# Attention and expert kernel: probabilities turned by a transposing DMA in place of TensorE

## The diff under test

The probabilities of a unit are split into two fp16 parts in SBUF, before they are turned: ScalarE copies the high part, VectorE subtracts it to give the low part, and one transposing DMA issued by SyncE turns both (128 x 1024) into `PT`, from which TensorE multiplies with the values. The two banks of the transposes become a second bank each for content and position scores. The score writes and reads move from SyncE's queue to ScalarE's, the reads at fixed steps; expert loads stay with SyncE between the transposing DMAs. TensorE's loop starts with the next unit's scores instead of ending with them. The order of loading and waiting at the end is adapted.

```diff
-    WRING, RING = 3, 3
-    PTR = 3
+    WRING, RING = 2, 3
+    PTR, PSR = 4, 3
-    LT, LH, LL, LV = 2, 2, 3, 4
+    LH, LL, LV = 1, 1, 4
+    READ_AT = {5: 0, 10: 1, 14: 2, 20: 3, 28: 4, 35: 5, 42: 6, 50: 7}
+    LOAD_AT = {7: 3, 15: 4, 22: 5, 28: 6, 34: 7}
-        PTh = sb("PTh", [P, PTR, S], F16)
-        PTl = sb("PTl", [P, PTR, S], F16)
+        parts = sb("parts", [P, PSR, 2 * S], F16)
+        PT = sb("PT", [P, PTR, 2 * T, P], F16)
...
-        ac_ps, y_ps, bd_ps, tp_ps, x1_ps, x3_ps, pv_ps = bank[0], bank[1], bank[2], bank[3:5], bank[5], bank[6], bank[7]
+        ac_ps, y_ps, bd_ps, x1_ps, x3_ps, pv_ps = bank[0:2], bank[2], bank[3:5], bank[5], bank[6], bank[7]
...
         def scores_bank(b):
-            return y_ps if b == 1 else bd_ps
+            return bd_ps[b % 2]
+        def content_bank(k):
+            return ac_ps[k % 2]
...
+            def turn_parts(k):
+                ge(sp, "lo_made", k + 1)
+                ge(sp, "pv_mm", k - PTR + 1)
+                sp.dma_start_transpose(out=PT[:, k % PTR, :, :], in_=parts[:, k % PSR, :]).then_inc(s_turned[k % PTR], 16)
...
+            for step in range(0, LAST + 1):
+                for k in due(step, LL, UNITS + 1):
+                    turn_parts(k)
+                if step in LOAD_AT:
+                    load_expert(LOAD_AT[step])
...
-            def evac_high(k):
-                ge(act, "turned_mm", k + 1)
-                ge(act, "pv_mm", k - PTR + 1)
-                act.activation(PTh[:, k % PTR, :], turned_bank(k)[:, :], ACT.Copy).then_inc(s["hi_made"], 1)
+            def high_part(k):
+                ge(act, "exp_done", k + 1)
+                if k >= PSR:
+                    ge(act, s_turned[(k - PSR) % PTR], 16 * ((k - PSR) // PTR + 1))
+                act.activation(parts[:, k % PSR, 0:S], scores_of(k), ACT.Copy).then_inc(s["hi_made"], 1)
...
+                if t == T - 1:
+                    write_scores(d)
...
-                ge(pe, "scored", k)
+                ge(pe, "scored", k - 1)
...
-                for c in range(T):
-                    mm = pe.transpose(turned_bank(k)[:, c * P:(c + 1) * P], scores_of(k)[:, c * P:(c + 1) * P], idf)
-                mm.then_inc(s["turned_mm"], 1)
...
             def weighted_v(k):
-                ge(pe, "hi_made", k + 1)
-                ge(pe, "lo_made", k + 1)
+                ge(pe, s_turned[k % PTR], 16 * (k // PTR + 1))
...
-            def evac_low(k):
+            def low_part(k):
                 ge(dve, "hi_made", k + 1)
-                ge(dve, "pv_mm", k - PTR + 1)
-                V.tensor_tensor(PTl[:, k % PTR, :], turned_bank(k)[:, :], PTh[:, k % PTR, :],
+                V.tensor_tensor(parts[:, k % PSR, S:2 * S], scores_of(k), parts[:, k % PSR, 0:S],
                                 ALU.subtract).then_inc(s["lo_made"], 1)
```

More of the change, by code:

```diff
@@ L174, in build @@
         bank = [ctx.enter_context(nc.psum_tensor(f"bank{i}", [P, 512], F32)) for i in range(8)]
-        ac_ps, y_ps, bd_ps, tp_ps, x1_ps, x3_ps, pv_ps = bank[0], bank[1], bank[2], bank[3:5], bank[5], bank[6], bank[7]
-        turn_ps, heads_ps = (ac_ps, bd_ps, tp_ps[0], tp_ps[1]), (x3_ps, pv_ps, y_ps, x1_ps)
-        x1T_ps, x2T_ps, lg_ps, v_ps = bd_ps, y_ps, y_ps, pv_ps
+        ac_ps, y_ps, bd_ps, x1_ps, x3_ps, pv_ps = bank[0:2], bank[2], bank[3:5], bank[5], bank[6], bank[7]
+        turn_ps, heads_ps = (ac_ps[0], bd_ps[0], ac_ps[1], bd_ps[1]), (x3_ps, pv_ps, y_ps, x1_ps)
+        x1T_ps, x2T_ps, lg_ps, v_ps = bd_ps[0], y_ps, y_ps, pv_ps
         p_ps = {2: y_ps, 3: y_ps}
-        q_ps = (tp_ps[0], y_ps, tp_ps[1], y_ps)
+        q_ps = (bd_ps[1], y_ps, ac_ps[1], y_ps)
         k_ps = (pv_ps, y_ps, y_ps, y_ps)
@@ L187, in build @@
             lg_mm lg_copied lg_max lg_off lg_exp route_step cw_made
-            bd_mm bd_out ac_mm scored exp_done turned_mm hi_made lo_made pv_mm
+            bd_mm bd_out ac_mm scored exp_done hi_made lo_made pv_mm
             angle_mm angle_cos angle_sin angle_sum angle_hi angle_lo diag_mm diag_low diag_placed
@@ L196, in build @@
         s_read = [sem(f"scores_read{r}") for r in range(RING)]
+        s_turned = [sem(f"parts_turned{r}") for r in range(PTR)]
         s_out = sem("out_written")
@@ L205, in scores_bank @@
         def scores_bank(b):
-            return y_ps if b == 1 else bd_ps
-        def turned_bank(k):
-            return tp_ps[k % 2] if k < UNITS - 3 else (x3_ps, bd_ps, ac_ps)[k - UNITS + 3]
+            return bd_ps[b % 2]
+        def content_bank(k):
+            return ac_ps[k % 2]
         def down_tiles(e, half):
@@ L483, in evac_scores, with write_scores, read_scores @@
                 act.activation(bdw[:, d % WRING, t, 1:S + 1], scores_bank(b)[:, :], ACT.Copy).then_inc(s["bd_out"], 1)
+                if t == T - 1:
+                    write_scores(d)
+            def write_scores(d):
+                act.wait_ge(s["bd_out"], T * (d + 1))
+                if d == 0:
+                    act.wait_ge(s["pad_set"], 1)
+                act.dma_start(scratch[d].rearrange("(p w) -> p w", p=P),
+                              bdw[:, d % WRING, :, :].rearrange("p t s -> p (t s)")).then_inc(s_written[d % WRING], 16)
+            def read_scores(d):
+                ge(act, s_written[d % WRING], 16 * (d // WRING + 1))
+                if d >= RING:
+                    ge(act, "lo_made", first_unit[NT + d - RING] + T)
+                act.dma_start(bdr[:, d % RING, :, :].rearrange("p t s -> p (t s)"),
+                              scratch[d, S:S * (S + 1)].rearrange("(p w) -> p w", p=P)).then_inc(s_read[d % RING], 16)
             def turn_high(p):
@@ L544, in _ @@
             for step in range(0, LAST + 1):
+                for k in due(step, LH, UNITS + 1):
+                    high_part(k)
                 for kind, j in pieces.get(step - 1, []):
@@ L549, in _ @@
                     evac_scores(evac_at[step])
+                if step in READ_AT:
+                    read_scores(READ_AT[step])
                 if step < UNITS:
@@ L571, in _ @@
                         copy_linear(j)
-                for k in due(step, LH, UNITS):
-                    evac_high(k)
                 for kind, what in pieces.get(step - 1, []):
@@ L599, in position_scores @@
                     ge(pe, "slot_qv", slots_made("qv", n))
-                ge(pe, "bd_out", b if b > 2 else b - 1)
+                ge(pe, "bd_out", b - 1)
                 r = slice(SLOT * g, SLOT * (g + 1))
@@ L644, in content_scores @@
                     ge(pe, "slot_qu", slots_made("qu", n))
-                ge(pe, "scored", k)
+                ge(pe, "scored", k - 1)
+                if k == 1:
+                    pe.wait_ge(s["slot_qu"], slots_made("qu", 2))
                 r = slice(SLOT * g, SLOT * (g + 1))
-                mm = pe.matmul(ac_ps[:, :], slot["qu"][r, n, t * P:(t + 1) * P], slot["k"][r, n, :], start=True,
+                mm = pe.matmul(content_bank(k)[:, :], slot["qu"][r, n, t * P:(t + 1) * P], slot["k"][r, n, :], start=True,
                                stop=not turned(k))
@@ L655, in turned_scores @@
                 low, high = t * P, (t + 1) * P + 1
-                below = [(turned_q[:, h % 2, rp, t * P:(t + 1) * P], enc[:, ep, 0:low], ac_ps[:, 0:low])
+                below = [(turned_q[:, h % 2, rp, t * P:(t + 1) * P], enc[:, ep, 0:low], content_bank(k)[:, 0:low])
                          for rp, ep in TERMS if low]
-                above = [(turned_q[:, h % 2, rp, t * P + 1:(t + 1) * P + 1], enc[:, 2 + ep, high:S], ac_ps[:, high:S])
+                above = [(turned_q[:, h % 2, rp, t * P + 1:(t + 1) * P + 1], enc[:, 2 + ep, high:S], content_bank(k)[:, high:S])
                          for rp, ep in TERMS if high < S]
@@ L686, in weighted_v @@
                     ge(pe, "out_copied", NG)
[L687 to L690, removed]
+                for m in range(2 * T):
+                    c, low = divmod(m, 2)
+                    mm = pe.matmul(pv_ps[:, i * VC:(i + 1) * VC], PT[:, k % PTR, low * T + c, :], vv[:, c, h, 0:VC],
+                                   start=(m == 0), stop=(m == 2 * T - 1))
                 mm.then_inc(s["pv_mm"], 1)
@@ L758, in _ @@
             for step in range(0, LAST + 1):
[L759 to L764, removed]
+                if step + 1 < UNITS:
+                    content_scores(step + 1)
+                if step + 1 in evac_at:
+                    position_scores(evac_at[step + 1])
+                if step + 1 < UNITS and turned(step + 1):
+                    turned_scores(step + 1)
                 for k in due(step, LV, UNITS + 1):
@@ L770, in _ @@
                     weighted_v(k)
[L771 to L776, removed]
                 if step in ANGLES_AT:
@@ L781, in _ @@
                 if step == LOGITS_AT:
-                    pe.wait_ge(s["bd_out"], 2)
                     pe.wait_ge(s["wr_lo"], 1)
@@ L826, in _ @@
             pe.wait_ge(s["heads_made"], 2 * NG)
+            pe.wait_ge(s["scored"], UNITS)
```

(15 more changed lines are left out.)

## What the kernel has to compute

```python
xn = layernorm(x)                                # x: 8 x 512 x 128; a core has 512 x 128
# attention: 16 heads of 8, with relative positions
AC = einsum('bihd,bjhd->bhij', q + u, k)
BD = relative_shift(einsum('bihd,jhd->bhij', q + v, p))
attn = softmax((AC + BD) / sqrt(d))              # per core and head 512 x 512
att = einsum('bhij,bjhd->bihd', attn, val).reshape(b, s, d) @ Wf + bf
# experts: 8, the top 2 of a softmax router weigh them; every expert is computed for every token
for e in range(8):
    x1, x3 = split(xf @ W13[e])
    out += cw[:, e:e+1] * ((silu(x1) * x3) @ W2[e])
y = x + att + out
```

## The kernel as it stood

| | |
|---|---|
| time, median of 2 runs | 220.79 us (220.28 to 221.3) |
| the profiled execution: its time, span of its slowest core | 218.11 us, 216.3 us |
| TensorE busy | 180.0 us (83%) |
| VectorE busy | 157.8 us (73%) |
| ScalarE busy | 140.6 us (65%) |
| GpSimd busy | 125.1 us (58%) |
| main DMA queue: MB, share of 16 engines' span | 23.45 MB, 36.4% |

### Profiler output for the unedited kernel

The page is one execution under the profiler, slowest core; times in us unless marked ns, Lnnn a source line. Parts: engine busy times, 40 slices in busy tenths (PEclk is TensorE's granted clock), DMA queues, the critical chain, the costliest instruction groups (busy, mean ns, idle before and its releaser), DMA issues.

```text
span 216.3 us, 4945 instructions; the slowest of 8 cores (212.6 to 216.3 us)
## 1 busy us (share of the span) xinstructions
PE 180.0 (83%) x1716; PEld 121.9 (56%) x1716; DVE 157.8 (73%) x338; ACT 140.6 (65%) x264; POOL 125.1 (58%) x165
## 2 busy tenths in 40 slices
PE   0394999885769996999888898989979999998864
PEld 0342446553248655577455666756667577757653
DVE  1839766886885856787697695776958978679752
ACT  3773444676274885568667957775777866678852
POOL 9723028335244657087888698597985974355300
PEclk9997559999587997999999999999999999999997
DMA  6973015574176564500625362614600741000001
GB/s 170 252 207 117 0 65 134 183 205 133 65 150 142 197 192 105 185 14 0 227 68 198 98 194 79 216 73 126 194 3 0 199 129 70 0 5 0 3 0 48
DMA packets 8175, 24.03 MB, mean 111 GB/s; under 512 B 1176, under 2 KB 4184, under 8 KB 6104
## 3 DMA queue, kind: packets, MB, share of 16 engines
q1 hardware_dynamic: 7864, 23.45, 36.4%
q10 hardware_dynamic: 288, 0.28, 0.5%
HBM read 15.06 MB, written 8.67 MB: 110 GB/s over the span
## 4 chain that ended last, share of the span: by engine, by line
PE 50%; DVE 17%; issue 11%; POOL 10%; ACT 8%; DMA 2%; DVEq 0%; POOLq 0%; ACTq 0%
PE bank L708 9%; PE bank L661 7%; PE bank L676 6%; PE bank L647 6%; PE bank L720 5%; PE bank L632 4%; PE bank L635 3%; DVE PTl L956 3%; DVE hb L987 3%; PE bank L689 3%; ACT hb L505 2%; DMA acc<-x 2%; DVE bdr L949 2%; POOL xn L367 2%; PE bank L588 2%
## 5 line engine op out<-in xcount | busy, mean ns | idle before, releaser
L494 ACT ACTIVATE bdr<-bdr,nmax 128x512 f32<-128x512 f32 x64 | 46.4, 724 | 22.2 <-DVE nmax L949 21.8
L956 DVE TENSOR_TENSOR PTl<-bank,PTh 128x512 f16<-128x512 f32 x64 | 43.6, 683 | 3.6 <-ACT PTh L499 3.5
L676 PE MATMUL bank<-tab,bdr 128*128 128x128 f32 x256 | 39.3, 277 | 3.5 <-DVE PTl L956 2.9
L499 ACT ACTIVATE PTh<-bank 128x512 f16<-128x512 f32 x64 | 37.5, 589 | 6.7 <-PE bank L676 6.5
L708 PE MATMUL bank<-xnT,w 128*128 128x512 f16 (+1 forms) x144 | 37.6, 400 | 1.7 <-DVE placed L883 1.3
L676 PEld LDWEIGHTS bank<-tab,bdr 128*128 128x128 f32 x256 | 29.0, 142 | 15.3 <-issue 10.1
L647 PE MATMUL bank<-slot_k,slot_qu 32*128 32x512 f16 x64 | 25.6, 401 | 12.7 <-DVE nmax L949 9.9
L386 POOL TENSOR_SCALAR hh<-hb 128x512 f16<-128x512 f32 (+1 forms) x24 | 14.8, 616 | 27.0 <-DVE hb L995 26.2
L389 POOL TENSOR_TENSOR hl<-hb,hh 128x512 f16<-128x512 f32 (+1 forms) x24 | 27.8, 1159 | 2.0
L949 DVE CUSTOM_DVE_ANT_0 bdr<-bank,placed 128x512 f32<-128x512 f32 x32 | 22.0, 688 | 7.4 <-PE bank L661 7.1
L987 DVE SCALAR_TENSOR_TENSOR hb<-hb,bank 128x512 f32<-128x512 f32 (+1 forms) x24 | 16.5, 686 | 13.9 <-ACT hb L505 13.9
(11 more groups left out here) (131 smaller groups left out, 337.9 us busy)
## 6 DMA issues: line engine op xcount, KB each, us to landing
scratch<-bdw SPq DMA_DIRECT2D x8, 1026.0 KB, 8.2
bdr<-scratch SPq DMA_DIRECT2D x8, 1024.0 KB, 5.3
wstage<-W SPq DMA_DIRECT2D x8, 344.0 KB
w2stage<-W SPq DMA_DIRECT2D x8, 128.0 KB
trig_sb<-trig SPq DMA_DIRECT2D x1, 640.0 KB, 7.8
enc<-encoded SPq DMA_DIRECT2D x1, 513.0 KB, 9.6
w2stage<-W SPq DMA_DIRECT2D x8, 44.0 KB
tab<-table SPq DMA_DIRECT2D x1, 320.0 KB, 4.9
```

Source lines behind the costliest of these rows:

```text
L494: act.activation(e, e, ACT.Exp, bias=nmax[:, k % GU:k % GU + 1], scale=-1.0).then_inc(s["exp_done"], 1)
L499: act.activation(PTh[:, k % PTR, :], turned_bank(k)[:, :], ACT.Copy).then_inc(s["hi_made"], 1)
L676: mm = pe.transpose(turned_bank(k)[:, c * P:(c + 1) * P], scores_of(k)[:, c * P:(c + 1) * P], idf)
L956: V.tensor_tensor(PTl[:, k % PTR, :], turned_bank(k)[:, :], PTh[:, k % PTR, :], ALU.subtract).then_inc(s["lo_made"], 1)
```

## Expected

TensorE set the pace before; after the change VectorE would be the bound at 2.1 us a unit, GpSimd close behind, with 2.46 expected. 220.8 - 16 + 2 = 207 us, with 196 to 232 us 8 times in 10.

## Timing with the edit

The edit cost 14.7% of the run time.

The kernel after takes 255.19 us (median of 11 runs, 249.4 to 261.12) against 220.71 us before (median of 10): the ratio is 1.147, with a 95% interval of 1.134 to 1.161. Set beside that ratio, the kernel before stands at 251.6 / 1.147 = 219 us; beside the experiments it took 216.7 to 217.7 us.

What follows compares the result with a forecast made beforehand.

Steps and rivals of the forecast that it cites:

- the DMA hide inside the loop: Each unit's chain: the added DMA hides within the lag, some 6 us; only the last unit pays about 2 us more.
- at about the same size: In the loop, VectorE and ScalarE keep their two operations a unit, 683 and 589 ns, nearly unchanged.
- the pace-setter: In the loop over 64 units before the change, TensorE sets the pace, busy 17.31 to 19.32 of 20 us.
- 16 us for its 39 us less work: Loop: 256 fp32 transposes, 39.3 us busy, leave TensorE; 63 units at 0.26 us less each save 16 us.
- the 2.46 us a unit: Expected loop time per unit, from 2.72; not VectorE's bound of 2.1, because TensorE and VectorE still wait for each other.
- a second bank was to lift: Content matmul: a second score bank lifts its wait for VectorE's addition, where TensorE stood idle 12.7 us.
- The rival: Transposing DMA occupying its queue 3.0 us or more sets the units' pace, about 240 us; slower by over 2% got 0.29.

## Looking back

### Why the prediction was wrong

The forecast was 207 us (196 to 232); the kernel took 255.2, and was 14.7% slower than before.

**Main cause: the DMA in every unit's chain.** This is the step that failed. The forecast let the DMA hide inside the loop, because a plain 256 KB store had landed in 2.0 us and the lag left some 6 us. That store, the last of the kernel, ran beside nothing else. The transposing DMAs land in 3.2 us when neither score moves nor expert loads are under way, but 43 of 64 overlapped a 1 MB score move and took 6.9 us in the median, up to 15.2. Then ScalarE waits for a free buffer of the split probabilities (55.7 us in all) and TensorE for the turned ones (38.7 us), and the other engines behind them. With that DMA taken out, the turning left out and six buffers for three, the kernel took 233.9 us and not 251.6: 17.7 us, half of the loss. With the score moves cut to 32 KB and the DMA kept it took 235.4, so most of that is collision with the score moves (cutting them also spares the waits for the score reads themselves, so the two runs do not divide it exactly). With a plain copy of the same bytes in place of the transposing DMA it took 242.2: the bytes do part of the harm, the transposing the rest.

**Second cause: an operation that was not the same any more.** The forecast kept VectorE's low part and ScalarE's copy "at about the same size". ScalarE's stayed near (589 to 630 ns). The low part now reads two SBUF inputs in place of one, and it and GpSimd's instructions hold each other up: 927 ns in the mean beside a GpSimd instruction, 685 without. With its input back in PSUM (other values there, so not the true low part), on top of the removed DMA, the low part took 683 ns, GpSimd's two splits of the experts' hidden values 619 and 1156 ns (892 and 1358 without that), and the kernel 223.9 us: another 10.0 us, though the bank for it was taken from the position scores.

**The gain that never came.** The forecast made TensorE the pace-setter and counted 16 us for its 39 us less work; the 2.46 us a unit behind that was set between 2.1 and 2.72 and not worked out. At 223.9 us, with both causes out and no transposes left, the kernel is still 2.9% (1.4 to 4.3) slower than the one before. Adding unneeded matmuls of 43.3 us busy time to it cost only 2.7 us (226.6 us). So in this kernel work of the size of the transposes is worth 2.7 us and not 16. Two things went with the added work: the granted clock between 100 and 140 us rose from 0.83 to 0.96, that is, less of the time at 1.2 GHz and more at 2.4 GHz, and TensorE's idle time fell from 54.5 to 36.1 us, where it was 36.3 us before the change. Taking the transposes away thus left TensorE a lower clock and more idle time; how much each accounts for, no run shows. With 75.1 us added the kernel took 237.4 us: beyond about the old load, more work for TensorE does lengthen it. The wait for VectorE ahead of the content-score matmul, which a second bank was to lift, only fell from 12.7 to 8.5 us in the kernel after.

**What is left, 6 us** (223.9 against 217.7 of the kernel before in the same series), was not isolated by a run. The score reads now start at fixed steps on ScalarE's queue, behind the next write. In the kernel without the turning DMA two of them made 28 us of the chain, one landing only after 17.4 us; at 223.9 us the longest landing of a score move was still 15.7 us; before, score writes and reads landed in 9.1 us at most. Another candidate is made by the experiment itself: with one bank less for position scores TensorE waited 14.8 us for it, 1.4 before the change. How much of the 6 us either explains stays open, as does how the DMA engines share between the two queues: cutting the score moves in quarters, meant to show it, made the kernel slower (272.7 us) and loaded ScalarE with issues as well.

**The rival** that was named for the slower side, a transposing DMA that holds its queue for 3.0 us a unit, gave 240 us; it had the right culprit, but not the mechanism. An issue held the queue for 1.24 us in the median, though up to 8.5 us when others were in flight; what costs is the landing beside other traffic.

### What to carry to other kernels

A DMA put into a repeated chain should be costed beside the traffic it will meet, by the longest landing in the trace and not by a lone transfer; a wait on it in an in-order engine holds up all else on that engine. When an input moves from PSUM to SBUF, count how many SBUF inputs the VectorE instruction then has and what GpSimd does meanwhile. Before counting a gain from work taken off a busy TensorE, ask what would wait in its place and what its clock does with less to do; adding work back and timing it prices that work.

### What the runs showed that was not expected

- Extra matmuls of 43.3 us busy time cost 2.7 us (223.9 to 226.6); the granted clock rose with them, and TensorE's idle time shrank.
- On the slowest core a 256 KB copy within SBUF landed in 2.3 us at best and 12.3 at worst, its transposing form in 3.0 and 15.2, in one and the same loop.
- Cutting the score moves from 8 KB to 2 KB a row, the same bytes, made the kernel slower (251.6 to 272.7 us) and let the transposing DMAs land no sooner: medians of 4.9 to 6.2 us over the cores, for 4.1 to 5.2.
